# TensorE's 32 stages: a loop of two stages, or all written out

### What is the reference?

```python
def gnn(x, Wqkv, bqkv, Wproj, bproj, adj):
    qkv = (x @ Wqkv + bqkv).reshape(b, n, 3, h, dh)
    q, k, v = jnp.transpose(qkv, (2, 0, 3, 1, 4))
    mask = adj + jnp.eye(n, dtype=adj.dtype) > 0
    scores = jnp.einsum('bhnd,bhmd->bhnm', q, k) * scale
    scores = jnp.where(mask[None, None], scores, jnp.finfo(scores.dtype).min)
    attn = jax.nn.softmax(scores, axis=-1)
    y = jnp.einsum('bhnm,bhmd->bhnd', attn, v)
    y = jnp.transpose(y, (0, 2, 1, 3)).reshape(b, n, e)
    return y @ Wproj + bproj

x = _layernorm(x + gnn(x, *layer0, adj))
x = _layernorm(x + gnn(x, *layer1, adj))
```

### What does the change do?

TensorE's program no longer goes through `stages` with its two loops. All 32 stages are written out, each with its own number k, and so every wait of TensorE is on a constant. The order of TensorE's work and the values of its waits are the same. The programs of the other four engines are not changed; they keep `stages`.

```diff
--- before.py
+++ after.py
@@ -429,7 +429,8 @@
                     if before:
                         project(n, p, k)
 
-            stages(pe, stage)
+            for k in range(2 * STAGES):
+                stage(PAIRS * k, k % 2, int(k >= STAGES), k)
 
             transpose_probs(ALL_PAIRS, 0, False)
```

### What does the profiler show before the change?

The page is one execution under the profiler, slowest core; times in us unless marked ns, Lnnn a source line. Parts: engine busy times, 40 slices in busy tenths (PEclk is TensorE's granted clock), DMA queues, the critical chain, the costliest instruction groups (busy, mean ns, idle before and its releaser), DMA issues.

```text
span 1949.8 us, 53214 instructions
## 1 busy us (share of the span) xinstructions
PE 1851.9 (95%) x23568; PEld 1459.5 (75%) x23568; DVE 1313.2 (67%) x1679; ACT 784.8 (40%) x1289; POOL 262.7 (13%) x395
## 2 busy tenths in 40 slices
PE   5999999999999999999899999999999999999976
PEld 4777777777777777777677777777777777777764
DVE  3577676676765767766777766767657676677765
ACT  3444344343443434444444443434434343344422
POOL 0011111111111111111211111111111111111111
PEclk9999999999999999999999999999999999999988
DMA  7222221222221222211522212222212222122111
GB/s 163 55 56 66 56 55 40 60 57 56 61 55 40 57 55 67 55 50 45 125 55 67 55 45 54 57 56 61 57 39 56 55 67 56 34 61 61 42 36 34
DMA packets 109920, 113.20 MB, mean 58 GB/s; under 512 B 7040, under 2 KB 72576, under 8 KB 109696
## 3 DMA queue, kind: packets, MB, share of 16 engines
q1 hardware_dynamic: 109696, 109.65, 22.2%
HBM read 76.07 MB, written 33.55 MB: 56 GB/s over the span
## 4 chain that ended last, share of the span: by engine, by line
PE 92%; issue 2%; ACT 2%; DVE 2%; DMA 1%; SPq 1%; ACTq 0%; POOLq 0%; POOL 0%; DVEq 0%
PE acc L300 58%; PE acc L389 17%; PE att L337 6%; PE att L325 5%; PE att L365 5%; ACT xT_hi L450 1%; ACT v_rows L466 1%; DMA bias_out<-in_L_gnn_bproj 0%; DVE probs L566 0%; DVE w_lo L619 0%; DMA w_raw<-in_L_gnn_Wqkv 0%; DVE stats L603 0%; DVE x_res L600 0%; ACT probsT L471 0%; DMA x_in<-in_x 0%
## 5 line engine op out<-in xcount | busy, mean ns | idle before, releaser
L457 ACT ACTIVATE qkT<-acc,bias_qkv 128x512 f32<-128x512 f32 x256 | 176.2, 689 | 758.9 <-PE acc L300 748.8
L300 PE MATMUL acc<-xT_hi,w_hi 128*128 128x512 f32 x1024 | 439.3, 429 | 21.7 <-DVE w_lo L619 17.3
L300 PE MATMUL acc<-xT_hi,w_lo 128*128 128x512 f32 x1024 | 413.7, 404 | 0.0
L300 PE MATMUL acc<-xT_lo,w_hi 128*128 128x512 f32 x1024 | 412.8, 403 | 0.0
L600 DVE TENSOR_TENSOR x_res<-acc,x_res 128x512 f32<-128x512 f32 x128 | 88.3, 690 | 323.1 <-PE acc L389 322.9
L466 ACT ACTIVATE v_rows<-acc 64x256 f32<-64x256 f32 x512 | 193.6, 378 | 251.9 <-PE acc L300 243.5
L300 PEld LDWEIGHTS acc<-xT_hi,w_hi 128*128 128x128 f32 x1024 | 198.3, 194 | 71.1 <-issue 18.3
L713 POOL TENSOR_TENSOR var_eps<-mean_var,epsilon 128x1 f32<-128x1 f32 x128 | 30.4, 237 | 1624.5 <-DVE mean_var L606 1624.5
L300 PEld LDWEIGHTS acc<-xT_hi,w_lo 128*128 128x128 f32 x1024 | 198.1, 193 | 48.7
L300 PEld LDWEIGHTS acc<-xT_lo,w_hi 128*128 128x128 f32 x1024 | 198.7, 194 | 38.1 <-issue 0.2
L580 DVE TENSOR_REDUCE row_sum<-probs 128x16 f32<-128x1024 f32 x128 | 154.9, 1210 | 103.1 <-ACT probs L477 103.1
(11 more groups left out here) (50 smaller groups left out, 2346.0 us busy)
## 6 DMA issues: line engine op xcount, KB each, us to landing
x_in<-in_x SPq DMA_DIRECT2D x64, 256.0 KB, 5.0
x_res<-in_x SPq DMA_DIRECT2D x64, 256.0 KB, 2.7
hidden<-x_res SPq DMA_DIRECT2D x64, 256.0 KB, 2.1
x_in<-hidden SPq DMA_DIRECT2D x64, 256.0 KB, 4.8
x_res<-hidden SPq DMA_DIRECT2D x64, 256.0 KB, 2.7
out<-x_res SPq DMA_DIRECT2D x64, 256.0 KB, 2.1
w_raw<-in_L_gnn_Wqkv SPq DMA_DIRECT2D x16, 256.0 KB, 5.1
qkT<-in_L_gnn_Wqkv SPq DMA_DIRECT2D x8, 256.0 KB, 8.7
```

The source lines that it names most:

```text
L300: last = nc.tensor.matmul(acc[:, lane, :], fixed, moving, start=(kt == 0 and i == 0), stop=(kt == KT - 1 and i == 2))
L457: nc.scalar.activation(qkT[:, par, u, :], acc[:, lane, :], ACT.Identity, bias=bias_qkv[:, layer, u:u + 1]).then_inc(unit_saved[lane], 1)
```

### How long did it take before?

| | before |
|---|---|
| time, median of three (lowest to highest) | 1952.54 us (1947.74 to 1952.76) |
| the profiled execution | 1951.77 us, span 1949.8 us |
| busy: TensorE matmul | 1851.9 us (95%), 23568 instructions |
| busy: VectorE | 1313.2 us (67%) |
| busy: ScalarE | 784.8 us (40%) |
| busy: GpSimd | 262.7 us (13%) |
| mean granted clock of TensorE | 0.976 |
| DMA queue of the instructions | 210 packets, 3.44 MB, 0.8% of 16 engines' span |
| the chain that ended last | PE 92%, issue 2%, ACT 2%, DVE 2%, DMA 1%, SPq 1% |

### What happened to the run time?

New time over old: 0.9657, so faster.

The kernel took 1885.37 us (median of four runs, 1882.72 to 1885.94) against 1952.44 us before (1947.74 to 1952.76). The ratio is 0.9657, with a 95% interval of 0.9643 to 0.9670: 67.1 us less. The profiled execution after took 1882.72 us.

What follows compares the result with a forecast made beforehand. The prediction took TensorE to bound the kernel. Of 69 us at most saved at ten jumps back, 14 us were given back through VectorE's jumps, leaving 55 us saved: 1897 us, range 1879 to 1917.

Steps and rivals of the forecast that it cites:

- two terms: The forecast's two sums: 69 us at most saved at TensorE's ten jumps back, and 11 to 17 us given back.
- TensorE's jump back: At the end of a loop pass on TensorE: each jump costs 6.90 us, idle time plus a slower block.
- ScalarE's copy: Named by the trace at the first idle before the scores, 1.61 us; the prediction said TensorE waits on no such copy.
- loading of code: Before the first 49 and last 15 score products: idle of 1.61 and 2.14 us, taken as instruction loading behind the jump.
- Straight code pays nothing: At stage borders without a jump: stages meet without idle time, so written-out TensorE code should have no stop.
- what VectorE gives back: At VectorE's masking after its own jump: TensorE waits 1.1 to 1.7 us, ten times, 11 to 17 us back.
- 0.5 us of slack: At a smooth border: VectorE's masking ends at 1120.3 us, TensorE needs it at about 1120.8.
- main term: TensorE's jumps back in both layers' loops: ten times 6.9 us, 69 us at most saved.
- The way to slower: At all 31 stage borders: entering any freshly loaded stage costs 6.9 us, giving 2097 us; chance of slower 0.03.

### Why was the prediction right in its cause and too large in two terms?

**TensorE's jump back is the cause.** The prediction read 6.9 us off each of ten jumps back and put it down to code that is loaded only after the jump. That held. Before, TensorE stood idle twice at each jump, 42.0 us in all, and then worked for 3.4 to 6.8 us at a granted clock of 0.50, and this slower work cost the other 23.9 us: 65.9 us, against 64.3 us that the stages got shorter and 67.1 us by the times (1952.44 to 1885.37). With only the other four engines written out and TensorE still looping, the time did not move (ratio 1.0006, 0.9996 to 1.0016), so a collision of the engines' jumps had no part in it. Nor had ScalarE's copy, which the trace names at four of the stops: at a border without a jump the scores start a microsecond before that copy ends (1116.91 and 1117.93 us).

**It is loading of code, in two pieces.** The hint for the jump back took away the first stop of each border and left the second (1919.53 us); placing the loop's first instruction at the start of a block of 256 took away the second and left the first, made longer (2.1 to 4.0 us; 1930.49 us in all); both together left no stop at any of the ten jumps. A short loop of two passes at ten borders, whose body had just been run, cost 0.03 us a jump. The packets of the instruction queue say the same: in the kernel before, each of the 20 stops ended 1.2 to 2.1 us after such a packet had landed, and the packet ahead of a second stop started only after the first products were running (at one border the products resumed at 1175.06 us, the packet started between 1175.5 and 1175.6, and the next products came at 1177.97). With the other four engines written out the queue still moved 210 packets, so these are TensorE's. The queue moved 3.05 MB in 186 packets, 16.4 KB each, once the ten jumps were gone, 24 packets fewer than before. That the jump waits for such a packet is read from these times; how TensorE orders its loading is not shown.

**Straight code pays nothing.** The prediction took this from borders inside a pass. After the change the undisturbed stages last 56.44 to 56.47 us, as they did in the loop (56.46), so neither the longer program nor the constant waits cost or gain anything. It holds for this program, not for every place of the code: in the two kernels whose loops start at a block of 256, the scores of one slot in stage 15, which is written out and follows no jump, stop for 0.64 and 1.09 us with "issue" in the middle of the set. That cost no time, since the stage lasts 63.74 and 63.75 us there and 63.75 us in the changed kernel.

**The step that failed: what VectorE gives back.** The prediction priced VectorE's jump like a stop of TensorE, 1.6 to 2.2 us (it says the first; its rows have 1.61 us for the first and 2.14 for the second), and with 0.5 us of slack let TensorE wait 11 to 17 us in all, perhaps with a short fall of the clock. VectorE's jump costs 0.37 us, TensorE waits about 0.16 us at each border, and the ten come to 1.6 us. With all five engines written out that is gone too: the ten stages last 56.46 us each. TensorE's price did not carry over because it is not a price of jumping: in TensorE's own program it fell from some 6.6 us to 0.03 us with a short body. A pass of VectorE has about 105 recorded instructions (1679 over 32 stages), one of TensorE 2946 (23568 matmuls and as many weight loads over 32 stages, two stages a pass). That VectorE's code simply stays loaded fits these numbers, but no run made VectorE's pass longer.

The slack was too large as well. The prediction added the scores (0.91 us) and a block (3.00 us), but durations of matmuls overlap (one of 0.40 us starts at 1100.12 us, the next at 1100.36), and the transposes of the kernel before began 3.75 us after the scores (1116.91 us), not 3.91:

```profile
1120.66 1.04 PE L337 MATMUL att<-ident,probs 128*128 128x128 f32 x8
```

That is 0.38 us behind the end of the masking (1119.05 + 1.23 = 1120.28 us). About 0.14 us passes between the two even where TensorE waits (1140.97 + 1.23 = 1142.20 us to 1142.34 in the kernel after), which leaves 0.24 us. A jump of 0.37 us overruns this by 0.13 us, and the transposes came 3.88 - 3.75 = 0.13 us later. With 0.5 us of slack such a jump would have cost nothing.

**The size of the main term.** Ten times 6.9 us was read off one pass of the second layer; the ten measure 5.9 to 7.1 us. With 65.9 for 69 and 1.6 for 14 the sum would have been 1888 us; that the two errors, 3.1 and 12.4 us, go opposite ways and partly cancel is luck. The rest to 1885.37 lies outside the borders: the stage at the change of layer took 65.92 us before and 63.75 us after. That is not TensorE's jump, since it took 63.73 us with TensorE looping and the others written out. In the trace of before, TensorE waits there 2.36 us for VectorE's masking, in that of after 1.74 us, and the block behind the wait takes 4.26 us, with the granted clock at 0.50 from 946 to 948 us, in place of 2.80: 0.62 + 1.46 = 2.08 us of the 2.17. Why that wait was longer stays open.

**The way to slower** was that every freshly loaded stage stops. Of the 31 borders of the changed kernel, none stopped for code.

### What carries over to other kernels?

Where the busiest engine loops over a long body, compare the stage with the jump to a stage inside the pass: idle time marked "issue", or put on a copy that the engine does not wait for, in two pieces and followed by work at a granted clock of 0.50, was the price of the jump here, 6.6 us each. Write that engine's stages out; the loops of the other engines (about 105 recorded instructions a pass on VectorE) could stay here, at a cost of 1.6 us together. Do not carry the price of a jump from one engine to another without looking at how much code each has in a pass: here it was 6.6 us on TensorE with 2946 recorded instructions, and 0.37 us on VectorE with about 105.

### What did the runs show of the hardware that was not expected?

- Where the code lies mattered: the same loop, moved to the start of a block of 256 instructions, was 20.6 us faster (1951.09 to 1930.49 us).
- The loop with both hint and aligned head ran through its jumps and stopped behind its exit: 3.5 us idle at each of two exits, and the block behind took 5.42 and 4.97 us in place of 3.00.
- The fall of the granted clock to 0.50 behind the jumps added more than half to the idle time before it (23.9 us of slower work beside 42.0), and the length of the stop did not decide it: behind one stop of 2.92 us the clock stayed at 1.00, behind others of 2.18 and 3.54 us it was at 0.52 and 0.50.
